# A decoder layer on one core: head queries split 128 + 64 rows, latent rows by transposes, earlier padding, 39 expert steps

**Profiler page.** How to read it: one execution, slowest core, us unless ns; L and a number is a source line. 1 busy time by engine, 2 the same in 40 slices (tenths; PEclk the granted TensorE clock), 3 DMA queues, 4 the chain that set the end, 5 groups by cost and what they waited for, 6 DMA issues and landing times.

```text
span 2270.8 us, 35542 instructions
## 1 busy us (share of the span) xinstructions
PE 2109.2 (93%) x11660; PEld 1532.7 (67%) x11661; DVE 955.1 (42%) x3159; ACT 578.7 (25%) x1738; POOL 382.7 (17%) x536
## 2 busy tenths in 40 slices
PE   4877999999999998999999999999999994999997
PEld 2555777777777777777777777777777773555554
DVE  0243445534544454445435552555354432222222
ACT  2121233223322322233223222322232231111111
POOL 0121111121102210221022111211220100111111
PEclk8977999999999999999999999999999996999999
DMA  9200110111011101110120012000100503333333
GB/s 317 72 22 28 46 48 1 47 66 38 1 47 66 38 1 48 66 38 1 47 84 20 2 47 84 20 29 19 56 1 18 247 1 141 77 61 60 65 65 60
DMA packets 34224, 124.82 MB, mean 55 GB/s; under 512 B 6221, under 2 KB 6861, under 8 KB 27566
## 3 DMA queue, kind: packets, MB, share of 16 engines
q1 hardware_dynamic: 25454, 99.36, 12.5%
q0 software_dynamic: 8320, 18.94, 4.4%
q10 hardware_dynamic: 288, 4.46, 0.5%
HBM read 97.23 MB, written 25.51 MB: 54 GB/s over the span
## 4 chain that ended last, share of the span: by engine, by line
PE 82%; DVE 8%; issue 4%; DMA 2%; ACT 1%; POOL 1%; SPq 1%; DVEq 0%; POOLq 0%; ACTq 0%
PE ps L462 37%; PE ps L840 7%; PE ps L821 5%; PE ps L601 5%; PE ps L822 5%; PE ps L812 4%; PE ps L528 3%; PE ps L641 3%; PE ps L558 2%; PE ps L828 2%; PE ps L559 2%; DVE space L1259 1%; DVE space L1261 1%; PE ps L573 1%; PE ps L613 1%
## 5 line engine op out<-in xcount | busy, mean ns | idle before, releaser
L462 PE MATMUL ps<-space 128*128 128x256 f32 (+7 forms) x4720 | 1010.9, 354 | 41.7 <-DMA space<-in_ctxT 15.9
L462 PEld LDWEIGHTS ps<-space 128*128 128x128 f32 (+2 forms) x4720 | 723.6, 190 | 254.6 <-issue 121.6
L1104 ACT ACTIVATE space<-space 128x256 f32<-128x256 f32 x256 | 130.1, 508 | 592.6 <-DVE space L1346 581.8
L1346 DVE CUSTOM_DVE_ANT_0 space<-ps,space 128x256 f32<-128x256 f32 x256 | 108.6, 424 | 386.6 <-PE ps L822 373.4
L840 PE MATMUL ps<-space 128*128 128x512 f32 x512 | 265.6, 601 | 0.5 <-ACT space L1115 0.4
L1340 DVE TENSOR_TENSOR space<-ps,space 128x256 f32<-128x256 f32 x256 | 107.6, 420 | 353.1 <-PE ps L812 351.6
L821 PE MATMUL ps<-space 128*128 128x256 f32 x512 | 164.8, 404 | 22.7 <-DVE space L1340 14.6
L1115 ACT COPY space<-ps 128x128 f32<-128x128 f32 x256 | 68.1, 266 | 387.9 <-PE ps L462 387.9
L1640 POOL TENSOR_TENSOR space<-space 128x1024 f32<-128x1024 f32 x40 | 86.9, 2173 | 461.5 <-DVE space L1225 461.5
L812 PE MATMUL ps<-space 96*128 96x128 f32 x1024 | 156.2, 275 | 0.0
L822 PE MATMUL ps<-space 128*128 128x256 f32 x512 | 154.8, 384 | 0.0
(11 more groups left out here) (167 smaller groups left out, 2219.6 us busy)
## 6 DMA issues: line engine op xcount, KB each, us to landing
space<-in_w_experts SPq DMA_DIRECT2D x6, 2176.0 KB, 21.7
space<-routed_tokens SPq DMA_DIRECT2D x42, 258.0 KB, 2.6
space<-in_wk SPq DMA_DIRECT2D x8, 1024.0 KB, 4.9
space<-in_wv SPq DMA_DIRECT2D x8, 1024.0 KB, 5.8
space<-in_wr SPq DMA_DIRECT2D x8, 1024.0 KB, 4.8
space<-in_x SPq DMA_DIRECT2D x16, 512.0 KB, 3.6
space<-in_wg SPq DMA_DIRECT2D x8, 1024.0 KB, 5.7
space<-in_wo SPq DMA_DIRECT2D x8, 1024.0 KB, 4.7
```

Source lines behind the costliest of these rows:

```text
L462: last = mm(dst, a, b, start=(n == 0), stop=(n == len(pairs) - 1))
L1104: fn(prob[u % 2], prob[u % 2], ACT.Exp, bias=negmax[:, u % 4:u % 4 + 1], scale=-1.0, accum_out=psumr[:, u % 4:u % 4 + 1]).then_inc(s["exp_ ...
L1346: nc.vector.tensor_tensor_reduce(out=prob[u % 2], in0=ps[:, score_bank(u, alone), 0:T], in1=bias[p][:, u // XH, :], scale=-1.0, scalar=BIG ...
```

**Timings so far.**

| | before |
|---|---|
| median of 3 runs | 2277.85 us (2273.71 to 2278.09) |
| profiled execution | 2272.62 us, span 2270.8 us |
| TensorE matmul busy | 2109.2 us, 93% |
| VectorE busy | 955.1 us, 42% |
| ScalarE busy | 578.7 us, 25% |
| GpSimd busy | 382.7 us, 17% |
| chain that ended last | TensorE 82%, VectorE 8%, issue 4%, DMA 2% |

**Reference program.**

```python
x = x + _L0_attn_ref(layernorm(x), ...)      # the "front" of a batch
# cross attention: 16 heads, HD 128, rotary 64, KVC 128, QC 192
kv_c = kv @ W_kvc                            # latent, 256 x 128 a batch
q_c = q @ W_dq                               # 256 x 192 a batch
q_nope = (q_c @ W_uq)...;  q_rope = _rope(q_c @ W_qr)
scores = (q_nope . (kv_c @ W_uk) + q_rope . _rope(kv_c @ W_kr)) * scale, masked
x = x + (softmax(scores) @ (kv_c @ W_uv)) @ W_o
# experts: top 2 of 8, inner width 352
y1 = ragged_dot(x_sorted, w1, counts); y = ragged_dot(silu(gate) * up, w2, counts)
x = x + sum over k of y[k] * weight[k]
```

**Modification.** The query latent is stored as 128 rows and, twice, on both row halves, the remaining 64. A head query is two full 128-row matmuls into two PSUM banks, each completed by a 64-row matmul on its own half of the array. The latent's rows come from transposes of its columns. Padding rows are stored from unit 12 of the last pass on (three stores of 128 rows an expert, ahead of the last batch's scatter), and there are 39 steps.

```diff
-STEPS = (CHOICES * B * T // P + E - 1 + 1) // 2 * 2
+STEPS = CHOICES * B * T // P + E - 1
...
# TensorE
-            def latent_rows(n):
+            def latent_rows(n, m):
+                pe.wait_ge(s["kvcT_ready"], n + 1)
                 for h in range(HALF):
-                    last = accumulate(ps[:, 2, T + h * P:T + (h + 1) * P],
-                                      [(ctxT[:, k, h * P:(h + 1) * P], wkvc[:, k, :]) for k in range(KT)])
+                    last = nc.tensor.transpose(ps[:, 2, T + h * P:T + (h + 1) * P], kvcT[m][:, h * P:(h + 1) * P], ident)
                 last.then_inc(s["kvc_mm"], 1)
...
-                    last = accumulate(ps[0:QK, 2 + t, a * P:(a + 1) * P],
-                                      [(wdq[:, k, a * QK:(a + 1) * QK], x1T[:, k, t * P:(t + 1) * P]) for k in range(KT)])
+                    last = accumulate(ps[:, 2 + t, a * P:(a + 1) * P],
+                                      [(wdq[:, k, a * P:(a + 1) * P], x1T[:, k, t * P:(t + 1) * P]) for k in range(KT)])
...
-                if u == 0:
-                    latent_rows(n)
-                elif u == 1:
+                if u == 1:
+                    latent_rows(n, m)
                     hidden_transposes(n)
...
-                q = q_lat[p][0:QK, :, t * P:(t + 1) * P]
+                q = q_lat[p][:, :, t * P:(t + 1) * P]
                 b = query_bank(u, alone)
-                accumulate(ps[:, b, 0:P], [(wqk[0:QK, a, h * KVC:(h + 1) * KVC], q[:, a, :]) for a in range(2)])
+                mm(ps[:, b, T:T + P], wqk[:, h * KVC:(h + 1) * KVC], q[:, 0, :], start=True, stop=False)
+                after(pe, "max_ready", i * UNITS + u - (1 if alone else 0))
+                mm(ps[:, b + 1, T:T + P], wqr[:, h * P:(h + 1) * P], q[:, 0, :], start=True, stop=False)
                 for a in range(2):
-                    last = mm(ps[:, b, P:2 * P], wqr[0:QK, a, h * P:(h + 1) * P], q[:, a, :], start=(a == 0), stop=(a == 1))
+                    rows = slice(a * REST, (a + 1) * REST)
+                    last = mm(ps[:, b + a, T:T + P], wq_rest[rows, h * P:(h + 1) * P], q[rows, 1, :],
+                              start=False, stop=True, tile_position=(a * REST, 0))
                 last.then_inc(s["head_mm"], 1)
...
# ScalarE
             def latents(n, m):
+                act.wait_ge(s["kvcT_mm"], n + 1)
+                after(act, "pv_mm", (n - 1) * UNITS)
+                nc.scalar.copy(kvcT[m], ps[:, 2, 0:T]).then_inc(s["kvcT_ready"], 1)
+
+            def latent_rows(n, m):
                 act.wait_ge(s["kvc_mm"], n + 1)
-                after(act, "pv_mm", (n - 1) * UNITS)
-                nc.scalar.copy(kvcT[m], ps[:, 2, 0:T])
                 nc.scalar.copy(kvc[m].rearrange("p k n -> p (k n)"), ps[:, 2, T:2 * T]).then_inc(s["kvc_ready"], 1)
...
# VectorE
-                tt(q_head[u % 2].rearrange("p a n -> p (a n)"), ps[:, query_bank(u, alone), 0:2 * P], qtab[:, u // XH, :], ALU.mult).then_inc(s["head_ready"], 1)
+                b = query_bank(u, alone)
+                tt(q_head[u % 2], ps[:, b:b + 2, T:T + P], qtab[:, u // XH, :].rearrange("p (a n) -> p a n", a=2), ALU.mult).then_inc(s["head_ready"], 1)
...
+            def pads():
+
+                dve.wait_ge(s["x2_stored"], (B - 1) * 16)
+                dve.wait_ge(s["taken_moved"], B - 1)
+                nc.vector.memset(pad_rows, 0.0)
+                tt(counts[:], taken[:], first_row[:], ALU.subtract).then_inc(s["zeros_set"], 1)
+                dve.wait_ge(s["zeros_set"], 1)
+                nc.vector.tensor_copy(pad_rows[:, C:C + 1].bitcast(I32), ids[:, NT:NT + 1]).then_inc(s["pads_set"], 1)
+                nc.vector.tensor_copy(count_int[:], counts[:]).then_inc(s["counted"], 1)
...
+                if u == 12 and n is None:
+                    pads()
...
# SyncE
-            store(B - 1, 1)
...
             for n in range(E):
-                first = sp.value_load(count_int[0:1, n:n + 1], min_val=0, max_val=B * T)
-                sp.dma_start(xs[bass.ds(first + n * REGION, P), :], zeros).then_inc(s["padded"], 16)
-            sp.dma_start(xs[SPARE:SPARE + P, :], zeros).then_inc(s["padded"], 16)
+                first = sp.value_load(count_int[0:1, n:n + 1], min_val=0, max_val=(B - 1) * T)
+                for more in range(0, T + P, P):
+                    sp.dma_start(xs[bass.ds(first + (n * REGION + more), P), :], pad_rows).then_inc(s["padded"], 16)
+            sp.dma_start(xs[SPARE:SPARE + P, :], pad_rows).then_inc(s["padded"], 16)
+            store(B - 1, 1)
             sp.wait_ge(s["scattered"], scatters(B))
             sp.wait_ge(s["table_ready"], 1)
-            sp.wait_ge(s["padded"], 16 * (E + 1))
...
# GpSimd
             layer_norm_roots(B - 1, "ln3")
+            pool.wait_ge(s["padded"], 16 * (E * (T + P) // P + 1))
             scatter(B - 1)
```

More of the change, by code:

```diff
@@ L40 @@
 KVC, QC = 128, 192
-QK = QC // 2
+REST = QC - P
 LOOKBACK, NEG = 8, -1e30
@@ L148, in program @@
         wkr = tiles(2 * P, 2)
-        wdq = tiles(KT * QC, KT)
+        wdq = tiles(KT * 2 * P, KT)
         stream = [tiles(KT * C, KT) for _ in range(3)]
@@ L177, in program @@
         kept_at = ar.at
-        wqk = tiles(2 * XH * KVC, 2)
-        wqr = tiles(2 * XH * 2 * ROT, 2)
+        wqk = ar.take(XH * KVC)
+        wqr = ar.take(XH * 2 * ROT)
+        wq_rest = ar.take(XH * P)
         qtab = tiles(HALF * 2 * P, HALF)
@@ L254, in block_of @@
             return w_experts[:, e * E_WORDS:(e + 1) * E_WORDS]
+        pad_rows = xres[0].rearrange("p k n -> p (k n)")[:, 0:XW]
         am.at = max(kept_at, front_at + E * E_WORDS)
@@ L261, in program @@
         m_y = [am.take(C) for _ in range(2)]
-        zeros = am.take(XW)
         past, past_tiles = (am.take((STEPS + 2) * E).rearrange("p (n e) -> p n e", e=E) for _ in range(2))
@@ L279, in program @@
             "wo_mm", "x1_ready",
-            "kvc_mm", "kvc_ready", "kr_mm", "kr_cos", "kr_sin", "kr_ready",
+            "kvcT_mm", "kvcT_ready", "kvc_mm", "kvc_ready", "kr_mm", "kr_cos", "kr_sin", "kr_ready",
             "seg_float", "late_set", "early_set", "bad_set", "bias_ready",
@@ L377, in _ @@
             load(wdq.rearrange(flat), "wdq", "cross_in")
-            sp.dma_start(wqr[0:QK], d["wqr"].rearrange("p (k n) -> p k n", k=2)).then_inc(s["cross_in"], 16)
+            load(wqr, "wqr", "cross_in")
+            load(wq_rest[REST:P], "wqr_rest", "cross_in")
             load(qtab.rearrange(flat), "c_qtab", "cross_in")
@@ L388, in front_loads @@
                 more = not isinstance(n, int) or n + 1 < B
-                sp.wait_ge(s["kvc_mm"], n + 1)
+                sp.wait_ge(s["kvcT_mm"], n + 1)
                 if r is not None:
@@ L443, in _, with next_rows @@
                 sp.dma_start(m_x[n], xs[bass.ds(row, P), :]).then_inc(s[f"m_x_in_{n}"], 16)
-            with sp.Fori(0, STEPS // 2) as pair:
-                for n in range(2):
[L446 to L450, removed]
+            def next_rows(j, n):
+                row = sp.value_load(step_tab[0:1, 1, bass.ds(j + 2, 1)], min_val=0, max_val=SPARE)
+                sp.wait_ge(s["m_x_transposed"], j + 1)
+                sp.wait_ge(s["m_picked"], j + 1)
+                sp.dma_start(m_x[n], xs[bass.ds(row, P), :]).then_inc(s[f"m_x_in_{n}"], 16)
+            with sp.Fori(0, STEPS // 2 - 1) as pair:
+                for n in range(2):
+                    next_rows(pair * 2 + n, n)
+            next_rows(STEPS - 3, 0)
             for n in range(2):
-                sp.wait_ge(s[f"m_x_in_{n}"], 16 * (STEPS // 2 + 1))
-                sp.wait_ge(s[f"m_added_{n}"], 16 * (STEPS // 2))
+                sp.wait_ge(s[f"m_x_in_{n}"], 16 * (STEPS // 2 + 1 - n))
+                sp.wait_ge(s[f"m_added_{n}"], 16 * (STEPS // 2 + 1 - n))
         @block.tensor
@@ L471, in _ @@
                 b = 4 * (h % 2)
-                mm(ps[0:QK, b, 0:KVC], uqT[:, h, 0:QK], ukT[:, h, :], start=True, stop=True)
-                mm(ps[0:QK, b, KVC:2 * KVC], uqT[:, h, QK:QC], ukT[:, h, :], start=True, stop=True)
+                mm(ps[:, b, 0:KVC], uqT[:, h, 0:P], ukT[:, h, :], start=True, stop=True)
+                mm(ps[0:REST, b, KVC:2 * KVC], uqT[:, h, P:QC], ukT[:, h, :], start=True, stop=True)
                 mm(ps[:, b + 1, :], uvT[:, h, :], xo[:, h, :], start=True, stop=True).then_inc(s["absorb_mm"], 1)
@@ L479, in _ @@
             pe.wait_ge(s["pick_set"], 1)
-            pe.wait_ge(s["cross_in"], 16 * 7)
+            pe.wait_ge(s["cross_in"], 16 * 8)
             pe.wait_ge(s["gap_in"], 16)
@@ L487, in latent_columns @@
                 after(pe, "qlat_ready", n * HALF)
-                accumulate(ps[:, 2, 0:T], [(wkvc[:, k, :], ctxT[:, k, :]) for k in range(KT)])
-            def latent_rows(n):
+                accumulate(ps[:, 2, 0:T], [(wkvc[:, k, :], ctxT[:, k, :]) for k in range(KT)]).then_inc(s["kvcT_mm"], 1)
+            def latent_rows(n, m):
+                pe.wait_ge(s["kvcT_ready"], n + 1)
                 for h in range(HALF):
```

(57 more changed lines are left out.)

**After the run.** Change in run time: -0.54%.

| | before | after |
|---|---|---|
| median, 9 runs each | 2277.85 us (2273.33 to 2281.72) | 2262.97 us (2260.50 to 2273.06) |
| ratio, 95% interval | | 0.9946 [0.9931, 0.9961] |
| profiled execution | 2272.62 us, span 2270.8 us | 2261.69 us, span 2259.9 us |
| TensorE matmul busy | 2109.2 us | 2117.8 us |

A forecast was written before the change was run, and what follows sets the result against it. TensorE, almost never idle in front-stage passes and expert steps, was taken as the bound, plus the pause before the first expert step; gains of 59 us less 4 us took 2277.85 to about 2222 us, range 2194 to 2246.

The forecast's parts named there:

- The head queries: Head queries, 256 units: a unit gains between 0.08 and 0.22 us, taken as 0.13 us, 33 us in all.
- the price of the pair: Head query's two 64-row matmuls on both row halves: 0.37 us as read, 0.225 us if the halves overlapped perfectly.
- the forecast's slower case: Head queries: halves do not overlap, pair costs 0.45 us, row-maximum wait stalls TensorE 0.25 us a unit; about 2315 us, chance 0.05.
- The wait for the row maximum: Head query's new wait where VectorE is late in the front stage: 4 us taken off the gain.
- The latent rows by transposes: Latent rows: eight matmuls (1.8 us) become two transposes (0.27 us), 1.5 us in each of 8 batches, 12 us.
- The step left out: Expert steps: one step fewer, 29 TensorE records, saves 8.3 us.
- the padding: Between last pass and expert steps: with padding stored earlier, token loads wait for the scatters, about 6 us sooner.

**Why the prediction was wrong.**

**The head queries, forecast to give 33 us, cost about 9 to 13 us: this is the miss.** The forecast was that a query would fall from 0.90 us to about 0.77 us, since its two 64-row matmuls run side by side on the two row halves. They do, but mostly they stand alone between 128-row matmuls, so that a query changes the array's shape twice. At a change the next weights are not loaded under the matmul before: the pair began 0.31 us instead of 0.22 us after the last whole matmul, took 0.43 us itself, and the matmul behind it took 0.96 us instead of 0.86 us. Against a fully overlapped pair (0.22 us) that is 0.09 + 0.20 + 0.10 us, about 0.2 us for each of the two switches and 0.39 us together, and the overlap gives back 0.22 us: a query that stands alone is 0.17 us longer than before. Units of a pass where the query adds two switches, one or none got 0.17 us longer, 0.02 us shorter and 0.22 us shorter. With the rests (the last 64 rows of the query latent) on the whole array, one after the other, and nothing else changed, the kernel took 2250.26 us instead of 2262.97 us; with the head queries undone altogether 2253.6 us; with four switches a query instead of two 2416.0 us, at most 36 us of it by a lower clock. The Trainium skill, page "TensorEngine Tiling (Array Packing)", "Key Properties", says that changing the tiling mode, not just the tile, drains TensorE. The trace fits it, with 0.09 us lost ahead of the pair, and shows as much lost again where the shape's first weights load in the open.

**The step that failed** was the price of the pair. The forecast took 0.32 us, between perfect overlap (0.225 us) and 0.37 us, read from a pair up to the transposes behind it. With its edges the pair cost 0.62 us (0.09 + 0.43 + 0.10). The pair of the reading was the last of a stretch of 64-row matmuls: its 0.37 us held a part of leaving that shape, and neither the entering nor the longer matmul behind. A price from inside a run of like work was used for a piece that stands alone; beside 64-row work the overlap was indeed full. The 0.45 us that the forecast's slower case allowed, two whole matmuls, was no bound either, since an alternation can cost more than either kind by itself. That case, at 2315 us, named the change of shape but held it to the lost overlap, and put the 64 us of loss on a wait that measured 3.6 us.

**Not every microsecond taken off TensorE counts.** The forecast multiplied a query's gain by all 256 queries, as TensorE was busy nearly all the time. With the rests left out, 114 us less of matmuls than with the whole-array rests made the kernel only 69.4 us faster (one run against a median): 9 of a pass's 32 units did not move at all, as VectorE or ScalarE sets their time, and 4 more moved little. By that share, an estimate, 0.13 us a query would have been worth about 20 us and not 33 us.

**The wait for the row maximum** was put at 4 us and measured 3.6 us, in the kernel with the whole-array rests as in the slower one. It is not the cause.

**The latent rows by transposes** were put at 12 us, 1.5 us a batch. The unit that had the eight matmuls became 1.55 us shorter, where 1.8 us were counted, and the two transposes, counted at 0.27 us, made the next unit 0.32 us longer: 1.2 us a batch, 8.6 us in the seven passes with a front. The mechanism was right; the size was a little off on both sides.

**The step left out and the padding** came as forecast: 8.2 us for a forecast 8.3 us, and 7.1 us for 6 us. TensorE's wait for the first tokens fell from 20.35 us to 13.30 us, since the loads start 2.6 us after the last scatter's issue and no longer behind nine padding stores.

**The start** was forecast only with the first batch's latent rows; the first scores come 3.1 us sooner. With these the account closes: 3.1 + 8.6 + 7.1 + 8.2 = 27.0 us gained, less 9 to 13 us for the queries, is 14 to 18 us, and 14.9 us was measured. TensorE begins on the first context 1.1 us sooner (52.36 us for 53.48 us). Its wait there fell by more, from 15.9 us to 9.4 us, mostly because its work ahead of the wait ends 5.3 us later: the products that make the query's weights, now cut into 128 and 64 columns, switch shape as well and take 1.64 us a head for 1.30 us, 16 heads. Why the context, whose load is issued 5.3 us later, is there 1.1 us sooner, and where the other 2 us come from, stays open.

**What to carry to other kernels.**

A 64-row matmul on half the array is worth its overlap only in a run of its own kind: count the changes of shape, about 0.2 us each here, against the rows saved, and put such pieces beside others of the same shape. A price for a short piece must be read where the same neighbours stand on both sides of it, and a saving on the busiest engine must be counted only in the stages where that engine, and no other's answer, ends last.

**What the runs showed that was not expected.**

The halves overlap fully, so the hardware does what the change wants: in the changed kernel a 64-row stretch of sixteen records took 0.99 us up to the 128-row matmul behind it (995.70 to 996.69 us), and 0.10 us of that is the switch. The remaining 0.89 us is half of 16 x 0.111 us, what sixteen records take one after the other. The whole loss sits at the edges.

Runs of one kernel differ by more than some of the effects, and go with the granted clock: with the rests on the whole array they lay between 2242.66 us (mean clock 0.972) and 2259.93 us (0.965). In its profiled run, the slowest, TensorE's clock fell to its lower level, 1.2 GHz, for 17 us in two of the passes, both times behind a 0.41 us wait and the router's narrow matmuls (8 columns); at the same place of the other passes it fell for 3.4 us or not at all. The first of the two (columns of the second fence below: window, us, busy us and records of PE, PEld, DVE, ACT and POOL, clock, DMA share, GB/s):

```profile
673.27 1.95 PE L467 MATMUL ps<-router,space 128*128 128x8 f32 x16 [0.41 <-ACT space L1039]
```

```profile
676.00:680.00 4.00, 4.00 (x9) 2.08 (x9) 0.43 (x2) 0.68 (x3) 0.00 (x0) 0.55 0.00 0
680.00:683.40 3.40, 3.40 (x12) 2.46 (x11) 0.00 (x0) 0.37 (x1) 0.00 (x0) 0.50 0.00 0
683.40:687.00 3.60, 3.60 (x14) 3.09 (x13) 2.42 (x7) 0.27 (x1) 0.00 (x0) 0.50 0.00 0
687.00:690.40 3.40, 3.40 (x8) 2.24 (x8) 0.00 (x1) 0.00 (x0) 2.17 (x1) 0.50 0.00 0
690.40:694.00 3.60, 3.60 (x14) 2.32 (x12) 2.00 (x6) 0.97 (x3) 0.54 (x1) 0.58 0.00 0
694.00:698.00 4.00, 4.00 (x21) 2.68 (x20) 3.02 (x17) 0.54 (x2) 1.64 (x1) 1.00 0.00 0
```

That pass was 8.8 us longer than the same pass with the head queries undone, the other one 8.5 us. For differences of ten microseconds the comparison by units and by stretches said more than one profiled run's total.
